# Low-rank mixer and LSTM on one core: waits regrouped, h written to its buffer at once, mixer in token halves

## The edit

GpSimd no longer copies h. VectorE writes the full h straight into `hs` (strided by position), and the low half is made from there. `y_sum` is split: the sum at the third step of eight, the scaling at the fourth, each behind the h of the step before; the bias addition comes first in its step. `xT` has two buffers, and x of block n+3 is turned one piece at a time at steps 4, 9, 13 and 17 of block n. The mixer is cut in halves of 128 tokens, three halves in every step, from step 0 on. TensorE's wait for the first seed in each step is gone (VectorE waits for it before it writes full h), and VectorE's wait for GpSimd's copy too.

```diff
-        xT = take(P, KC, TOK)
+        xT = [take(P, KC, TOK) for _ in range(2)]
...
-        hc = sb("hc", [P, 2, KC, NB], F32)
...
-        UM_AT, VM_AT, MIX_END, YT, HEAD = 3, 17, 32, 8, 104
-        MID_AT, OUT_AT = spread(2), spread(18)
+        MIX_END, YT, HEAD = 32, 8, 220
+        HALVES_A_STEP, TERMS = 3, KC + 1
+        UM0, MID0 = 0, 2 * KC
+        VM0 = MID0 + 2 * KC * TERMS
+        OUT0 = VM0 + 2 * KC
+        TURN_X_AT = (4, 9, 13, 17)
...
             def _(pool):
-                def y_sum(n, i):
-
-                    if i == 0:
-                        pool.wait_ge(hs_ok, n * TB + 2)
+                def y_sum(n, i, t):
+
+                    for half in range(2):
+                        pool.wait_ge(h32_ok[half], t)
+                        pool.sem_inc(pace["pool"], 1)
                     pool.wait_ge(y_ok, n * KC + (i + 1))
                     nc.gpsimd.tensor_tensor(
...
+                def y_scale(n, i):
+
                     pool.wait_ge(y_add, n * KC + (i + 1))
                     pool.sem_inc(pace["pool"], 1)
                     nc.gpsimd.tensor_scalar(y_t, y_t, 1.0 / H_SCALE, None, ALU.mult).then_inc(y_scaled, 1)
-
-                def keep_h(s, pos, t):
-
-                    pool.wait_ge(h32_ok[0], t + 1)
-                    pool.wait_ge(h32_ok[1], t + 1)
-                    pool.sem_inc(pace["pool"], 1)
-                    nc.gpsimd.tensor_copy(hs[:, :, :, bass.ds(pos, 1)].rearrange("p c b t -> p c (b t)"),
-                                          hc[:, s & 1]).then_inc(hs_ok, 1)
...
                     for s in range(TB):
-                        if s % YT == 0:
-                            y_sum(n, s // YT)
                         if s % KC == 0:
                             add_bias(n * (2 * KC) + (KC + s // KC), s // KC & 1, s // KC % KC)
-                        keep_h(s, (n & 1) * TB + s, n * TB + s)
+                        if s % YT == 2:
+                            y_sum(n, s // YT, n * TB + s)
+                        if s % YT == 3:
+                            pool.wait_ge(h32_ok[1], n * TB + s)
+                            pool.sem_inc(pace["pool"], 1)
+                            y_scale(n, s // YT)
...
             def _(pe):
+                def mid_term(m, buf, i):
+
+                    lc, half, term = i // (2 * TERMS), i // TERMS % 2, i % TERMS
+                    tokens = slice(P * half, P * half + P)
...
+                        nc.tensor.matmul(mix_out(5 + lc)[:, tokens], based[:, term, lc * P:(lc + 1) * P],
+                                         xT[buf][:, term, tokens], start=(term == 0), stop=False)
...
+                def mix(m, buf, s):
+
+                    for i in range(HALVES_A_STEP * s, HALVES_A_STEP * (s + 1)):
+                        if i < MID0:
+                            um_term(m, buf, i - UM0)
+                        elif i < VM0:
+                            mid_term(m, buf, i - MID0)
+                        elif i < OUT0:
+                            vm_term(m, i - VM0)
                         else:
...
+                            out_term(m, i - OUT0)
...
-                            mix(n + 2, s)
-                            pe.wait_ge(seed_ok[0], t + 1)
+                            mix(n + 2, blk & 1, s)
                             pe.wait_ge(h_ok[0], t + 1)
                             recur(s % 4, 0, (0, 1))
...
             def _(dve):
-                def turn_x(m, s, buf, nth):
-
-                    for B in (2 * s, 2 * s + 1) if s < 2 else ():
-                        if B == 0:
-                            dve.wait_ge(ld_x[buf], 16 * KC * nth)
-                            if not isinstance(m, int) or m > 0:
-                                dve.wait_ge(x2_ok, m * KC)
-                        nc.vector.transpose(xT[:, B, :].rearrange("p (b t) -> p b t", b=NB),
-                                            xn[:, buf, :, 32 * B:32 * B + 32]).then_inc(xT_ok, 1)
+                def turn_x(m, B, buf, nth):
+
+                    if B == 0:
+                        dve.wait_ge(ld_x[buf], 16 * KC * nth)
+                        if not isinstance(m, int) or m > 1:
+                            dve.wait_ge(x2_ok, m * KC - KC)
+                    nc.vector.transpose(xT[buf][:, B, :].rearrange("p (b t) -> p b t", b=NB),
+                                        xn[:, buf, :, 32 * B:32 * B + 32]).then_inc(xT_ok, 1)
...
-                def h_full(half, par, t):
+                def h_full(half, pos, t):
 
                     ch = slice(2 * half, 2 * half + 2)
-                    nc.vector.tensor_tensor(hc[:, par, ch, :], os_[half][:], tc[half][:],
+                    if half == 0:
+                        dve.wait_ge(seed_ok[half], t + 2)
+                    nc.vector.tensor_tensor(hs[:, ch, :, pos], os_[half][:], tc[half][:],
                                             ALU.mult).then_inc(h32_ok[half], 1)
...
-                            par = s & 1
-                            turn_x(n + 2, s, blk, r + 2)
-                            mix(n + 2, s)
+                            pos = blk * TB + s
+                            if s in TURN_X_AT:
+                                turn_x(n + 3, TURN_X_AT.index(s), 1 - blk, r + (2 + blk))
+                            mix(n + 2, blk, s)
                             if s % YT == YT - 2:
                                 turn_y(n, s // YT)
-                            dve.wait_ge(hs_ok, t + 1)
                             to_lanes(0, t)
```

More of the change, by code:

```diff
@@ L530, in lowrank_mixer_then_lstm @@
         ev_ok = sem("ev_ok")
-        hs_ok = sem("hs_ok")
         cell_ok = pair("cell_ok")
@@ L565, in mix_out, with step_after @@
             return mix_bank[i % 3]
-        UM_AT, VM_AT, MIX_END, YT, HEAD = 3, 17, 32, 8, 104
[L568 to L573, removed]
-        MID_AT, OUT_AT = spread(2), spread(18)
[L576 to L584, removed]
+        MIX_END, YT, HEAD = 32, 8, 220
[4 more added lines that the diff above has]
+        TURN_X_AT = (4, 9, 13, 17)
+        assert OUT0 + 2 * KC * TERMS == HALVES_A_STEP * MIX_END
+        def step_after(first, count):
+            return (first + count - 1) // HALVES_A_STEP
+        UM_AT, VM_AT = step_after(UM0, 2 * KC), step_after(VM0, 2 * KC)
+        MID_AT = [step_after(MID0, 2 * TERMS * (lc + 1)) for lc in range(KC)]
+        OUT_AT = [step_after(OUT0, 2 * TERMS * (B + 1)) for B in range(KC)]
         with nc.Block() as block:
@@ L603, in send_rows @@
                             "p (h c) -> p h c", h=2)).then_inc(ld_seed[buf], 16)
-                sp.wait_ge(xT_ok, KC)
-                load_x(sp, 2, 0)
+                for m in range(2, 4):
+                    sp.wait_ge(xT_ok, (m - 1) * KC)
+                    load_x(sp, m, m & 1)
                 for u in range(KC):
@@ L622, in _ @@
                             if k == 1:
-                                sp.wait_ge(xT_ok, n * KC + 2 * KC)
+                                sp.wait_ge(xT_ok, n * KC + 3 * KC)
                                 sp.sem_inc(pace["sp"], 1)
-                                load_x(sp, n + 3, 1 - blk)
+                                load_x(sp, n + 4, blk)
                             if k == 3:
@@ L633, in _ @@
                 sp.wait_ge(ld_x[0], 16 * KC * (NBLK // 2 + 2))
-                sp.wait_ge(ld_x[1], 16 * KC * (NBLK // 2 + 1))
+                sp.wait_ge(ld_x[1], 16 * KC * (NBLK // 2 + 2))
                 sp.wait_ge(st_y, 16 * NB * (NBLK + 1))
@@ L671, in _ @@
                 pool.wait_ge(state_ok, 5)
-                pool.sem_inc(hs_ok, 2)
                 with nc.Fori(0, NBLK, engines=[mybir.EngineType.Pool], hint_back_edge=True) as n:
                     for s in range(TB):
-                        if s % YT == 0:
-                            y_sum(n, s // YT)
                         if s % KC == 0:
                             add_bias(n * (2 * KC) + (KC + s // KC), s // KC & 1, s // KC % KC)
-                        keep_h(s, (n & 1) * TB + s, n * TB + s)
+                        if s % YT == 2:
+                            y_sum(n, s // YT, n * TB + s)
@@ L680, in _ @@
+                        if s % YT == 3:
+                            pool.wait_ge(h32_ok[1], n * TB + s)
+                            pool.sem_inc(pace["pool"], 1)
+                            y_scale(n, s // YT)
                 for i in range(KC):
-                    y_sum(NBLK, i)
+                    y_sum(NBLK, i, NBLK * TB)
+                    y_scale(NBLK, i)
             @block.tensor
             def _(pe):
-                def mix(m, s):
-                    if s == UM_AT:
-                        pe.wait_ge(xT_ok, m * KC + KC)
[L690 to L693, removed]
-                        mm.then_inc(um_ps, 1)
[L695 to L699, removed]
-                            pe.wait_ge(um_ok, m + 1)
[L701 to L705, removed]
-                        else:
[L707 to L728, removed]
-                            if B == 0:
```

(96 more changed lines are left out.)

## What the kernel has to compute

```python
u   = einsum('btd,bdr->btr', x, a2)
mid = gelu(einsum('btd,dl->btl', x, base_down) + einsum('btr,blr->btl', u, b2))
v   = einsum('blr,btl->btr', b1, mid)
x   = x + x + einsum('btl,kl->btk', mid, base_up) + einsum('bkr,btr->btk', a1, v)
xz  = x @ Wx + b                                   # 4 gates of 512
for t in range(1024):                              # h0 = cond, c0 = 0
    ai, af, ao, ag = split(xz[:, t] + h @ Wh, 4)
    c = sigmoid(af) * c + sigmoid(ai) * tanh(ag)
    h = sigmoid(ao) * tanh(c);  hs[:, t] = h
out = x + hs
```

## The kernel as it stood

| | before |
|---|---|
| time, median of 3 runs | 4320.64 us (4318.94 to 4321.92) |
| the profiled execution | 4319.4 us, span 4317.4 us |
| busy: TensorE, VectorE, ScalarE, GpSimd | 3817.0, 2910.3, 1883.7, 811.1 us |
| chain that ended last: TensorE, VectorE, ScalarE, issue | 53%, 25%, 13%, 5% |
| granted clock of TensorE from 2017 to 2020 us | 0.51 of full speed |
| the same from 2022 to 2130 us | 1.00 |
| weight load of `based` (128x128 f32), mean | 193 ns |
| two weight loads of `wx_m` product together | 0.30 us |
| VectorE's sum `z` in most steps | 0.22 us |

### Its profile

One profiled execution on the slowest core, in us unless ns is written; L12 is line 12 of the kernel. 1 busy time (PEld: TensorE's weight loads), 2 busy tenths in 40 slices (PEclk: granted clock), 3 DMA queues, 4 the chain that ended last, 5 costly groups with the idle time before them and its releaser, 6 DMA issues.

```text
span 4317.4 us, 183122 instructions
## 1 busy us (share of the span) xinstructions
PE 3817.0 (88%) x71544; PEld 2617.2 (61%) x71544; DVE 2910.3 (67%) x14930; ACT 1883.7 (44%) x8598; POOL 811.1 (19%) x1565
## 2 busy tenths in 40 slices
PE   4798989989989899888999988989889899998997
PEld 1366666666666666666666666666666666666665
DVE  3266676666677766676766667766766777666676
ACT  0044444444444444444444444444444444444444
POOL 0012121121111211112112121121211211112112
PEclk8999999999999999999999999999999999999999
DMA  9401111111111111111011111111111111111111
GB/s 294 162 22 29 27 27 25 29 27 30 27 27 29 25 27 27 30 28 28 23 30 27 29 28 27 30 25 27 27 29 30 27 25 27 27 30 29 27 28 27
DMA packets 140895, 161.72 MB, mean 37 GB/s; under 512 B 26232, under 2 KB 95864, under 8 KB 138912
## 3 DMA queue, kind: packets, MB, share of 16 engines
q1 hardware_dynamic: 136720, 144.85, 12.8%
q0 software_dynamic: 608, 4.26, 0.4%
q10 hardware_dynamic: 2736, 1.12, 0.1%
HBM read 64.60 MB, written 17.30 MB: 19 GB/s over the span
## 4 chain that ended last, share of the span: by engine, by line
PE 53%; DVE 25%; ACT 13%; issue 5%; DVEq 0%; POOL 0%; ACTq 0%; DMA 0%; SPq 0%; POOLq 0%
PE bank L752 35%; PE bank L741 9%; DVE zt L914 8%; DVE z L920 7%; ACT gt L833 6%; ACT bank L819 5%; DVE parts L926 4%; PE bank L704 3%; PE bank L726 3%; DVE h_st L954 2%; ACT os L838 2%; DVE h_st L941 1%; DVE hc L946 1%; DVE gt L933 1%; PE bank L692 1%
## 5 line engine op out<-in xcount | busy, mean ns | idle before, releaser
L752 PE MATMUL bank<-wh_hi,h_st 128*32 128x256 f16 x32768 | 1872.7, 274 | 399.3 <-DVE h_st L954 399.3
L752 PE MATMUL bank<-wh_lo,h_st 128*32 128x256 f16 x32768 | 1874.2, 273 | 0.0
L752 PEld LDWEIGHTS bank<-wh_hi,h_st 128*32 128x32 f16 x32768 | 991.9, 96 | 797.7 <-issue 745.9
L833 ACT ACTIVATE gt<-z 128x64 f32<-128x64 f32 x2048 | 510.4, 249 | 2183.4 <-DVE z L920 2183.4
L914 DVE STREAM_TRANSPOSE zt<-bank 128x256 f32<-128x256 f32 x2048 | 913.7, 446 | 735.6 <-PE bank L752 731.5
L741 PE MATMUL bank<-wx_m,arena 128*128 128x512 f32 x2088 | 1177.5, 647 | 0.7 <-DVE arena L906 0.7
L752 PEld LDWEIGHTS bank<-wh_lo,h_st 128*32 128x32 f16 x32768 | 973.9, 97 | 1.5
L819 ACT ACTIVATE bank<-arena,turn_mask 128x256 f32<-128x256 f32 x2050 | 942.7, 460 | 2.7 <-DVE arena L973 2.7
L658 POOL COPY arena<-hc 128x32 f32 x1024 | 248.2, 242 | 3264.3 <-DVE hc L946 3264.3
L920 DVE TENSOR_TENSOR z<-zt 128x64 f32<-128x64 f32 x2048 | 581.2, 284 | 35.2
L926 DVE SCALAR_TENSOR_TENSOR parts<-gt 128x32 f32<-128x32 f32 x2048 | 424.0, 207 | 245.3 <-ACT gt L833 245.3
(11 more groups left out here) (105 smaller groups left out, 1524.8 us busy)
## 6 DMA issues: line engine op xcount, KB each, us to landing
arena<-arena SPq DMA_DIRECT2D x1040, 64.0 KB, 2.0
arena<-in_L_cond_W_dram SPq DMA_DIRECT2D x16, 2048.0 KB, 18.3
arena<-in_x_dram SPq DMA_DIRECT2D x140, 128.0 KB, 3.2
out_dram<-arena SPq DMA_DIRECT2D x264, 64.0 KB, 1.7
arena<-in_L_cond_Wh_dram SPq DMA_DIRECT2D x4, 1024.0 KB, 23.7
arena<-in_L_cond_Wx_dram POOLq DMA_DIRECT2D x4, 1024.0 KB, 21.3
bias_r<-in_L_cond_b_dram ACTq DMA_DIRECT2D x1, 1024.0 KB, 5.4
arena<-in_L_cond_W_dram SPq DMA_DIRECT2D x1, 1024.0 KB, 9.3
```

What stands on the lines that cost most here:

```text
L752: mm = nc.tensor.matmul(z_bank[n_half][32 * q:32 * q + 4 * NB, 0:256], h_st[:, parity, kb, :], wh_v[part][:, kb, :, q, 64 * n_half:64 * n_ ...
L833: nc.scalar.activation(gt[half][:, 0:8, :], z[half][:], ACT.Tanh, scale=gate_s).then_inc(gt_ok[half], 1)
```

## On the chip

Faster: a run takes 4.1% less time than it did.

The changed kernel takes 4140.94 us (median of 4 runs, 4140.66 to 4146.24) against 4319.79 us for the kernel before, measured beside it: a ratio of 0.9589 with a 95% interval of 0.9572 to 0.9605, about 179 us less. The profiled execution took 4141.09 us, its span is 4137.0 us.

The account below looks back on a forecast made before the run. The prediction took the 3.80 us ring of each LSTM step as the bound. Savings of 32 x (3 x 1.26 + 2.67) = 206 us gave 4114 us, taken as 4120 for strided h writes, range 4085 to 4200.

Parts of the forecast that it names:

- The two gains: GpSimd collisions removed, 1.26 us three times a block, and 2.67 us back at each block's start: 206 us over 32 blocks.
- the common step: One LSTM step in the steady loop: taken as 3.80 us, with no gain for it in the sum.
- the ring: Recurrent matmuls, transposes, gates and new h of each LSTM step: said to set the steady loop's step at 3.80 us.
- The collision with GpSimd: In longer steps, VectorE's sum takes 1.30 us, ending with GpSimd's late bias addition: 1.26 us back three times a block.
- puts each of these three right behind new h: GpSimd's output sum, scaling and bias addition would run while VectorE waits for TensorE, giving back 1.26 us three times a block.
- The block's start: First three steps, with collision, x transposes and half clock, take 14.07 us instead of 11.40: 2.67 us back per block.
- The even spread gives nothing itself: Mixer terms spread evenly over steps: no gain, as a step's TensorE work of about 3.6 us stays below the ring.
- TensorE's own work with three halves: In each step, three mixer halves at 0.215 us are 0.65 us, making TensorE's work about 3.6 us, below the ring.
- The way to slower: Mixer halves: if weight loads set the pace, a step takes 4.15 us and the whole about 4470 us; slower 0.08.
- h written in strides: VectorE writing h in strides into the output buffer may cost a little, so 4120 us was taken instead of 4114.

## Afterwards

### Why the prediction was right, and which of its steps were not

The forecast was 4120 us, 4085 to 4200, and 4140.94 was measured. The total held by luck: two errors cancelled. The two gains that the prediction counted, 206 us in all, gave about 48 (1.5 us a block), and the common step, counted at nothing, gave 32 x 0.125 x 32 = 128 us.

**The main cause, missed.** Two instructions of the ring that sets the step, TensorE's first recurrent matmul and VectorE's first transpose, each carried two waits and now carry one. That is most of the gain. With both second waits put back alone in the new kernel, on semaphores already met, it took 4284 instead of 4141 us; of these 143 us about 24 came where TensorE's loop ends a pass, and about 119 in the steps. With nothing but the two waits moved in the old kernel it took 4202 instead of 4315 us (113 us). The common step fell from 3.80 to 3.67 us. The prediction took the ring's 3.80 us as fixed, and no term of its sum stood for the links of 0.14 us (last piece of h to matmul) and 0.10 us (matmuls to transpose) between a release and the start behind it, which are 0.04 and 0.02 us now. In the new kernel the waits put back were for semaphores met long before, so they held no engine themselves. The Trainium skill, Perfetto Trace Analysis, Identifying Dependency Chains, says that instructions waiting on several engines may have extra wait instructions inserted ahead of them; the trace agrees on VectorE, with 0.02 us of its queue in the link of 0.10 us, which is gone when one wait is left; TensorE's link of 0.14 us shows no such piece. The experiments show the cost of a second wait (0.10 us in TensorE's link, 0.07 in VectorE's; 0.09 and 0.07 in a common step). Why it costs that is not shown.

**The collision with GpSimd, right in kind and over-sized.** The prediction said that VectorE's sum was held for the length of GpSimd's bias addition, 1.26 us three times a block and once more at its start, and that the change gives all of it back. It gave back 0.49 of the 1.26: the long steps are 4.45 us, 0.77 above the common one. The step that failed is "puts each of these three right behind new h" (the output sum, its scaling and the bias addition): the bias addition waits for ScalarE, which has evacuated the projection already in the step before, so that it follows straight on the scaling. In the new kernel the scaling starts at 1912.66 us and takes 0.85, the bias addition starts at 1913.48, and VectorE's sum takes 1.00 instead of 0.22 us. Moving the scaling two steps later, alone, brought 88 us more (4053.26 us). Three such steps a block had been counted as 3 x 1.26 x 32 = 121 us; they gave 3 x 0.49 x 32 = 47 us besides the shorter ring. Nor is it GpSimd's new order alone that gave them: the long steps fell from 5.07 to 4.48 us with only the two waits moved in the old kernel, and to 4.45 with both put back in the new one, so either change does nearly all of it. The Trainium skill, SBUF — State Buffer, Who interferes with whom, says that a VectorE instruction with two inputs in SBUF contends with a GpSimd instruction that reads SBUF. The trace agrees: the sum beside the bias addition took 1.30 us instead of 0.22 and ended with it, and beside GpSimd's scaling of 0.85 us, in the kernel before, 0.41 us.

**The block's start, over-sized.** The prediction read 2.67 us of excess over three steps from one block, and multiplied by 32. That block was one of 9 (of the first 31) with a stretch at half clock, worth about 1.2 us each. Over all blocks the three steps took 13.18 us on average before and 11.24 after: 1.93 us came back, 0.4 of it from the shorter ring. But the collision there moved on rather than going away: the next step grew from 3.93 to 4.45 us.

**"The even spread gives nothing itself", half right.** For a ring of 3.80 us that was so: two whole terms made 3.84 us of TensorE's work, and the common step read 3.80 all the same. Against 3.67 us it is not: spreading the halves 2 and 4 in turn cost 34 us, and with the waits alone moved, steps behind two whole terms took 3.78 instead of 3.66 us. Halves and waits need each other for this part. TensorE's own work with three halves, forecast at about 3.6 us and below the ring, is 3.65 us and as long as the ring of 3.67.

**The way to slower, rightly given little weight.** If weight loads set the pace, the prediction said, halves would make each step longer. Six passes of 128 tokens take 0.67 us in the chain, 0.11 us a pass, though each weight load's record shows 0.19 us: loads are hidden, and halves cost no more than whole terms.

**h written in strides, about as said (a little for VectorE):** 15 and 5 ns more for the two instructions that touch it.

With the waits worth 113 us when they are moved first and about 119 when they are put back last (143 with the ends of TensorE's loop), some 60 to 66 us are left for halves, GpSimd's order, x turned ahead and the clock together. How that divides between the last three was not tried.

### What to carry to other kernels

In a serial ring, look at the gaps between a release and the start it releases, not only at who released whom: an instruction on the ring should carry a single wait, and any second condition belongs on an earlier instruction, or one with slack, that the first wait already implies. When the ring becomes shorter, work balanced against its old length must be spread again. When GpSimd's work is moved into a gap of VectorE, check what stands directly behind it in its queue, as the next instruction may be ready and slide into the ring.

### What the runs showed of the hardware that was not expected

A second wait on an instruction, for a semaphore met long before, made the common step 0.09 us longer on TensorE (3.76 instead of 3.67) and 0.07 on VectorE (3.74), and 3.83 us with both. The steps held by GpSimd did not grow: they stayed at 4.45 us with either wait, both or none put back. So the run as a whole took 91, 53 and 143 us more, and in the first and last of these about 23 us came at the seven ends of TensorE's loop. With its second wait back, TensorE stood still for 2.86 us at the first of them, where it had been 0.65; why is open.

f32 passes of 128 columns follow each other at 0.11 us, half of the 0.215 us of 256 columns, with a full 128 x 128 weight load of 192 ns in each. In the loop of the kernel before there were ten half-clock stretches, all at the start of blocks; the one at 2017 us (granted clock 0.51, the lower of the two levels, 1.2 GHz) came where TensorE had only a projection beside its recurrent matmuls and waited for a held ring. With three halves in every step from step 0 on there was none in the loop. It is not the shorter ring that removed them: with the two waits alone moved there were 21, and the mean granted clock was 0.982 against 0.988 to 0.990 before. With both waits put back in the new kernel there were three, all behind ends of TensorE's loop, after it had stood still. What is left is the mixer work in the first steps, x turned ahead or GpSimd's new order; they were not separated.
